# Attention over graphs: softmax rows normalised after the product with V instead of before it

### Which function is being tuned?

```python
q, k, v = heads(x @ Wq), heads(x @ Wk), heads(x @ Wv)
sim = einsum('bhid,bhjd->bhij', q, k) * 64 ** -0.5
sim = where(mask[:, None], sim, very_negative)
attn = softmax(sim, axis=-1)
out = einsum('bhij,bhjd->bhid', attn, v)
x = layernorm(x + heads_joined(out) @ Wo + bo)
# layer 1: h = layernorm(x) * gamma + beta, q, k, v = split(h @ w_qkv.T),
# mask | eye, the same attention, x = layernorm(x + out @ w_out.T + b_out)
```

### What does the change do?

The probabilities are no longer normalised. The two planes are made of 2^15 times the plain exponentials, with a constant as scale, so that one instruction covers the 512 columns of a head; the scale tasks are gone, and one reciprocal instruction serves a pair of heads. SyncE writes the reciprocals of a pair to DRAM (512 elements of four bytes) and reads them back with two transfers, each spread over 64 partitions. VectorE multiplies the attended rows by them while it takes them out of the bank into a new tile; ScalarE and GpSimd make the rounded part and the rest from that tile, and the bank is free after VectorE's read. The undoing of the scale of layer 1's V moves into the rows of the output weights, and q1, k1, v1 and o1 are split in later steps. All orders and the assignment of banks are new, and layer 1's tasks of one graph reach one step further back. Every buffer of one head's or pair's probabilities, planes and turned planes stays as it was.

```diff
 PE_ORDER = (
-    ("xt", -1), ("scores", 1, 0, -3), ("proj", 1, 5, -3), ("proj", 1, 3, -3), ("scores", 1, 1, -3),
-    ("proj", 0, 1, -1), ("pv", 1, 1, -4), ("pv", 0, 0, -2), ("pv", 0, 1, -2), ("pv", 1, 2, -4),
-    ("scores", 1, 2, -3), ("wo", 0, -2), ("proj", 0, 0, -1), ("proj", 1, 4, -3), ("scores", 1, 3, -3),
-    ("pv", 1, 3, -4), ("proj", 0, 2, -1), ("ht", -2), ("scores", 0, 0, -1), ("wo", 1, -4), ("scores", 0, 1, -1),
-    ("proj", 1, 1, -2), ("proj", 1, 0, -2), ("proj", 1, 2, -2), ("pv", 1, 0, -3),
+    ("xt", -1), ("proj", 1, 4, -4), ("scores", 0, 0, -2), ("proj", 0, 1, -1), ("ht", -3), ("proj", 0, 0, -1),
+    ("scores", 0, 1, -2), ("pv", 1, 3, -5), ("pv", 1, 0, -4), ("proj", 1, 1, -3), ("proj", 1, 0, -3),
+    ("proj", 1, 3, -3), ("proj", 1, 5, -3), ("proj", 1, 2, -3), ("scores", 1, 0, -3), ("pv", 0, 0, -2),
+    ("pv", 1, 1, -4), ("scores", 1, 1, -3), ("pv", 0, 1, -2), ("pv", 1, 2, -4), ("scores", 1, 2, -3), ("wo", 1, -5),
+    ("wo", 0, -2), ("proj", 0, 2, -1), ("scores", 1, 3, -3),
 )
...
 DVE_ORDER = (
+    ("max", 1, 3, 0, -4), ("max", 1, 3, 1, -4), ("xt_lo", -1), ("ot", 1, 2, -5), ("p2", 1, 2, 0, -4),
+    ("max", 0, 0, 0, -2), ("proj_lo", 1, 4, -4), ("max", 0, 0, 1, -2), ("proj_lo", 0, 2, -2), ("p2", 1, 2, 1, -4),
+    ("p2", 0, 0, 0, -2), ("max", 0, 1, 0, -2), ("ot", 1, 3, -5), ("recip", 0, 0, -2), ("max", 0, 1, 1, -2),
+    ("p2", 0, 0, 1, -2), ("stats", 1, -6), ("proj_lo", 1, 1, -3), ("p2", 0, 1, 0, -2), ("recip", 1, 2, -4),
+    ("recip", 0, 1, -2), ("ot", 1, 0, -4), ("p2", 0, 1, 1, -2), ("proj_lo", 1, 0, -3), ("aggr", 1, -6),
+    ("proj_lo", 1, 3, -3), ("p2", 1, 3, 0, -4), ("proj_lo", 1, 5, -3), ("max", 1, 0, 0, -3), ("max", 1, 0, 1, -3),
+    ("ot", 0, 0, -2), ("p2", 1, 3, 1, -4), ("proj_lo", 1, 2, -3), ("max", 1, 1, 0, -3), ("max", 1, 1, 1, -3),
+    ("recip", 1, 3, -4), ("ot", 0, 1, -2), ("p2", 1, 0, 0, -3), ("ot", 1, 1, -4), ("p2", 1, 0, 1, -3),
+    ("max", 1, 2, 0, -3), ("max", 1, 2, 1, -3), ("p2", 1, 1, 0, -3), ("y", 1, -5), ("y", 0, -2),
+    ("recip", 1, 0, -3), ("stats", 0, -2), ("recip", 1, 1, -3), ("aggr", 0, -2), ("p2", 1, 1, 1, -3),
 )
...
 SP_ORDER = (
+    ("nin", 1, 3, -5), ("turn", 1, 1, 0, -4), ("nin", 1, 0, -4), ("turn", 0, 0, 0, -2), ("nout", 0, 0, -2),
+    ("turn", 1, 1, 1, -4), ("turn", 0, 0, 1, -2), ("turn", 0, 1, 0, -2), ("turn", 1, 2, 0, -4), ("nin", 0, 0, -2),
+    ("nout", 0, 1, -2), ("turn", 0, 1, 1, -2), ("turn", 1, 2, 1, -4), ("nout", 1, 2, -4), ("nin", 0, 1, -2),
+    ("nin", 1, 1, -4), ("turn", 1, 3, 0, -4), ("store", -6), ("nout", 1, 3, -4), ("turn", 1, 3, 1, -4),
+    ("load_x", 0), ("turn", 1, 0, 0, -3), ("nin", 1, 2, -4), ("nout", 1, 0, -3), ("load_adj", 0),
+    ("nout", 1, 1, -3), ("turn", 1, 0, 1, -3),
 )
...
 FIRST = -max(user[-1] for user in ACT_ORDER)
-SPLITS = {FIRST: ("q0", "k0", "v0"), FIRST + 1: ("o0", "q1", "k1", "v1", "o1")}
-W_NAMES = SPLITS[FIRST] + SPLITS[FIRST + 1]
+LATER = max(FIRST, *(-user[-1] for user in PE_ORDER if user[:3] == ("scores", 0, 0))) + 1
+SPLITS = {FIRST: ("q0", "k0"), FIRST + 1: ("o0",)}
+SPLITS[LATER] = SPLITS.get(LATER, ()) + ("q1", "k1", "v1")
+SPLITS[LATER + 1] = ("o1",)
+W_NAMES = ("q0", "k0", "v0", "o0", "q1", "k1", "v1", "o1")
 STEPS = GRAPHS - min(user[-1] for order in (PE_ORDER, ACT_ORDER, DVE_ORDER, POOL_ORDER, SP_ORDER) for user in order)
...
-        scales = [[sb(f"scales{n}_{i}", [P, 2, CH]) for i in range(PAIRS[n])] for n in range(2)]
+
+        norms = [[sb(f"norms{n}_{i}", [P, NODES]) for i in range(2)] for n in range(2)]
+        ot = [[sb(f"ot{n}_{i}", [P, NODES]) for i in range(PAIRS[n])] for n in range(2)]
...
+        rows = [[nc.dram_tensor(f"rows{n}_{i}", (2, CH, P), f32).ap() for i in range(PAIRS[n])] for n in range(2)]
...
             if name == "pv":
-                return ot_lo_done[at[0]], pair_count(at[0], g, at[1])
+                return ot_done[at[0]], pair_count(at[0], g, at[1])
...
+            def rows_out(layer, pair, g):
+                sp.wait_ge(recip_done[layer], pair_count(layer, g, pair))
+                if g:
+                    sp.wait_ge(norms_done[layer][pair], 32 * g)
+                sp.dma_start(rows[layer][pair].rearrange("a c p -> p (a c)"),
+                             rsums[layer][pair][:].rearrange("p a c -> p (a c)"),
+                             allow_slow_non_contiguous=True).then_inc(rows_done[layer][pair], 16)
+
+            def norms_in(layer, pair, g):
+                sp.wait_ge(rows_done[layer][pair], 16 * (g + 1))
+                if before := earlier(layer, g, pair, 2):
+                    sp.wait_ge(ot_done[layer], pair_count(layer, *before))
+                for hh in range(2):
+                    sp.dma_start(norms[layer][pair % 2][hh * HEAD:(hh + 1) * HEAD, :],
+                                 rows[layer][pair][hh:hh + 1].rearrange("a c p -> a (c p)").broadcast_to([HEAD, NODES])
+                                 ).then_inc(norms_done[layer][pair], 16)
...
             def exponentials(layer, pair, hh, g, t):
                 act.wait_ge(max_done[layer], head_count(layer, g, pair, hh))
                 if g:
-                    act.wait_ge(recip_done[layer], head_count(layer, g - 1, pair, hh))
+                    act.wait_ge(recip_done[layer], pair_count(layer, g - 1, pair))
                 if last := last_user(t, E_USERS, E_BANK, "exp", layer, pair, hh):
                     (_, before, *at), of = last
                     act.wait_ge(p2_done[before], head_count(before, of, *at))
...
                 e.then_inc(exp_done[layer], 1)
 
             def first_plane(layer, pair, hh, g):
-                act.wait_ge(scale_done[layer], head_count(layer, g, pair, hh))
+                act.wait_ge(exp_done[layer], head_count(layer, g, pair, hh))
                 if before := earlier(layer, g, pair, 2):
                     act.wait_ge(turn_done[layer][before[1]][hh], 16 * (before[0] + 1))
-                for ic in range(CH):
-                    a = nc.scalar.activation(planes[layer][pair % 2][:, hh, ic, 0, :],
-                                             e_bank(layer, pair, hh)[:, ic * NODES:(ic + 1) * NODES], ACT.Copy,
-                                             scale=scales[layer][pair][:, hh, ic:ic + 1])
-                a.then_inc(p1_done[layer], 1)
+                nc.scalar.activation(planes[layer][pair % 2][:, hh, :, 0, :],
+                                     e_bank(layer, pair, hh)[:].rearrange("p (c j) -> p c j", c=CH), ACT.Copy,
+                                     scale=PLANE).then_inc(p1_done[layer], 1)
 
             def attended_hi(layer, pair, g):
-                act.wait_ge(pv_done[layer], pair_count(layer, g, pair))
+                act.wait_ge(ot_done[layer], pair_count(layer, g, pair))
                 if g:
                     act.wait_ge(wo_done[layer], g)
-                if layer and g == 0:
-                    act.wait_ge(v_back_done, 1)
-                nc.scalar.activation(ot_hi[layer][:, pair, :], bank_of("pv", layer, pair)[:, 0:NODES], ACT.Copy,
-                                     scale=v_back[:, pair:pair + 1] if layer else 1.0 / PLANE).then_inc(ot_hi_done[layer], 1)
+                nc.scalar.activation(ot_hi[layer][:, pair, :], ot[layer][pair][:],
+                                     ACT.Copy).then_inc(ot_hi_done[layer], 1)
...
+            def unscale_rows():
+
+                dve.wait_ge(scale_turned, 16 * PAIRS[1])
+                nc.vector.reciprocal(v_back[:], v_column[:]).then_inc(v_back_done, 1)
+                dve.wait_ge(v_back_done, 1)
+                dve.wait_ge(w_loaded["o1"], 16)
+                for c in range(PAIRS[1]):
+                    o = nc.vector.tensor_scalar(w_raw["o1"][:, c, :], w_raw["o1"][:, c, :], v_back[:, c:c + 1], None, ALU.mult)
+                o.then_inc(w_scaled, 1)
...
-            def reciprocals(layer, pair, hh, g):
-                dve.wait_ge(exp_done[layer], head_count(layer, g, pair, hh))
-                nc.vector.reciprocal(rsums[layer][pair][:, hh, :],
-                                     sums[layer][pair][:, hh, :]).then_inc(recip_done[layer], 1)
-
-            def plane_scale(layer, pair, hh, g):
-                dve.wait_ge(recip_done[layer], head_count(layer, g, pair, hh))
-                nc.vector.tensor_scalar(scales[layer][pair][:, hh, :], rsums[layer][pair][:, hh, :], PLANE, None,
-                                        ALU.mult).then_inc(scale_done[layer], 1)
+            def reciprocals(layer, pair, g):
+                dve.wait_ge(exp_done[layer], head_count(layer, g, pair, 1))
+                if g:
+                    dve.wait_ge(rows_done[layer][pair], 16 * g)
+                nc.vector.reciprocal(rsums[layer][pair][:], sums[layer][pair][:]).then_inc(recip_done[layer], 1)
 
             def plane_rest(layer, pair, hh, g):
                 dve.wait_ge(p1_done[layer], head_count(layer, g, pair, hh))
                 i = pair % 2
-                for ic in range(CH):
-                    o = nc.vector.scalar_tensor_tensor(
```

(126 more changed lines are left out.)

16 lines of the change are left out of this document (5 added, 11 removed).

### Where does the old version spend its time?

One profiled execution on the slowest core, in us unless ns is written; L12 is line 12 of the kernel. 1 busy time (PEld: TensorE's weight loads), 2 busy tenths in 40 slices (PEclk: granted clock), 3 DMA queues, 4 the chain that ended last, 5 costly groups with the idle time before them and its releaser, 6 DMA issues.

```text
span 1055.3 us, 31014 instructions
## 1 busy us (share of the span) xinstructions
PE 979.6 (93%) x9606; PEld 864.8 (82%) x9606; DVE 998.5 (95%) x3862; ACT 943.9 (89%) x2889; POOL 577.6 (55%) x904
## 2 busy tenths in 40 slices
PE   4499999999999999999999999999999999999874
PEld 3488888888888888888888888888888888888764
DVE  6589999999999999999999999999999999999973
ACT  3489999999999999999999999999999999999972
POOL 1245555665555666555556655555665555566532
PEclk9699999999999999999999999999999999999997
DMA  5346676776767677666667866676686776667643
GB/s 154 53 73 109 117 123 119 121 141 122 114 124 124 122 121 139 113 121 120 128 116 123 141 119 119 121 126 117 121 140 123 115 127 120 119 121 130 118 92 71
DMA packets 435043, 124.99 MB, mean 118 GB/s; under 512 B 415936, under 2 KB 434112, under 8 KB 434880
## 3 DMA queue, kind: packets, MB, share of 16 engines
q1 hardware_dynamic: 434880, 123.00, 65.4%
HBM read 13.90 MB, written 8.39 MB: 21 GB/s over the span
## 4 chain that ended last, share of the span: by engine, by line
DVE 61%; PE 15%; ACT 14%; issue 9%; DMA 1%; POOL 0%; ACTq 0%; SPq 0%; DVEq 0%; POOLq 0%
DVE probs L646 17%; DVE planes L666 17%; ACT planes L525 6%; DVE ot_lo L673 5%; ACT bank L514 5%; PE bank L337 4%; DVE scales L659 3%; DVE v L621 3%; PE bank L339 3%; PE bank L338 3%; PE bank L378 3%; PE bank L354 2%; DVE rsums L654 2%; DVE x_in L682 2%; DVE xt_lo L611 2%
## 5 line engine op out<-in xcount | busy, mean ns | idle before, releaser
L514 ACT ACTIVATE bank<-probs,negmax 128x256 f32<-128x256 f32 x768 | 367.5, 482 | 16.9 <-DVE negmax L646 13.0
L525 ACT ACTIVATE planes<-bank,scales 128x256 f16<-128x256 f32 x768 | 320.4, 476 | 41.7 <-DVE scales L659 39.4
L666 DVE SCALAR_TENSOR_TENSOR planes<-bank,scales,planes 128x256 f16<-128x256 f32 x768 | 330.3, 474 | 7.3 <-ACT planes L525 4.4
L646 DVE CUSTOM_DVE_ANT_0 probs<-bank,mask 128x256 f32<-128x256 f32 x768 | 287.2, 413 | 6.0 <-PE bank L354 5.7
L378 PE MATMUL bank<-turned,v 128*64 128x256 f16 x2816 | 180.3, 276 | 15.2 <-issue 10.5
L378 PEld LDWEIGHTS bank<-turned,v 128*64 128x64 f16 (+1 forms) x2816 | 146.6, 110 | 37.0 <-issue 25.8
L514 ACT ACTIVATION_READ_ACCUMULATOR bank<-probs,negmax 128x1 f32 x768 | 154.0, 201 | 0.0
L354 PE MATMUL bank<-k_hi,q_hi 64*128 64x256 f32 x768 | 131.3, 328 | 16.4 <-DVE negmax L646 9.5
L337 PE MATMUL bank<-xt_hi,w_hi_k 128*128 128x256 f32 x384 | 115.8, 302 | 10.6 <-DVE xt_lo L611 10.6
L337 PE MATMUL bank<-w_hi_o,ot_hi 128*128 128x256 f32 x384 | 116.0, 302 | 9.7 <-DVE ot_lo L673 7.1
L354 PEld LDWEIGHTS bank<-k_hi,q_hi 64*128 64x128 f32 x768 | 77.5, 185 | 57.6 <-issue 47.8
(11 more groups left out here) (98 smaller groups left out, 2685.0 us busy)
## 6 DMA issues: line engine op xcount, KB each, us to landing
x_in<-in_x SPq DMA_DIRECT2D x32, 256.0 KB, 3.1
out<-x SPq DMA_DIRECT2D x32, 256.0 KB, 2.3
turned<-planes SPq DMA_TRANSPOSE x384, 3.3
adj_in<-in_adj SPq DMA_DIRECT2D x32, 64.0 KB, 2.6
probs<-in_L_gnn_w_qkv SPq DMA_DIRECT2D x2, 512.0 KB, 7.8
turned<-in_L_gnn_w_qkv SPq DMA_DIRECT2D x1, 512.0 KB, 4.6
turned<-in_L_gnn_w_out SPq DMA_DIRECT2D x1, 512.0 KB, 9.1
probs<-in_L_gnn_Wq SPq DMA_DIRECT2D x1, 256.0 KB, 3.2
```

Source lines behind the costliest of these rows:

```text
L514: e = nc.scalar.activation(e_bank(layer, pair, hh)[:, ic * NODES:(ic + 1) * NODES], probs[layer][pair % 2][:, hh, ic, :], ACT.Exp, bias=ne ...
L525: a = nc.scalar.activation(planes[layer][pair % 2][:, hh, ic, 0, :], e_bank(layer, pair, hh)[:, ic * NODES:(ic + 1) * NODES], ACT.Copy, sc ...
L646: m = nc.vector.tensor_tensor_reduce(out=probs[layer][pair % 2][:, hh, ic, :], in0=s_ps[hh][:, ic * NODES:(ic + 1) * NODES], in1=mask[laye ...
L666: o = nc.vector.scalar_tensor_tensor(planes[layer][i][:, hh, ic, 1, :], e_bank(layer, pair, hh)[:, ic * NODES:(ic + 1) * NODES], scales[la ...
```

### How fast was the old version?

| | |
|---|---|
| time, median of 3 runs | 1059.64 us (1057.72 to 1068.8) |
| profiled execution | 1057.38 us, span 1055.3 us |
| busy: VectorE | 998.5 us (95%) |
| busy: TensorE | 979.6 us (93%), weight loads 864.8 us |
| busy: ScalarE | 943.9 us (89%) |
| busy: GpSimd | 577.6 us (55%) |
| DMA queue of SyncE | 434880 packets, 65.4% of 16 engines |
| chain that ended last | VectorE 61%, TensorE 15%, ScalarE 14%, issue 9%, DMA 1% |
| VectorE, 512 columns out of a bank into float16 (L621) | 671 ns |
| ScalarE, 512 columns out of a bank into a V plane (L491) | 596 ns |
| VectorE, reciprocals of the row sums (L654) | 59.4 us in 384 |
| GpSimd, 256-column sum of two tiles (L744) | 735 ns |
| from issue to landing, one transpose | 3.3 us |

### What happened to the run time?

Slower: a run takes 111.6% more time than it did.

The kernel after takes 2246.07 us (median of 4 runs, 2245.12 to 2251.38) against 1059.69 us for the kernel before: ratio 2.116, 95% interval 2.106 to 2.127. That is 1186 us longer, on the other side of the forecast and far outside its range. The profiled execution has a span of 2243.4 us.

The account below looks back on a forecast made before the run. The prediction took TensorE to become the limit at about 30.0 us a graph: 32 times 30.0 plus 66 for filling and draining plus 2 us gave 1028, and a little unhidden waiting made it 1032 us, range 1006 to 1068.

Parts of the forecast that it names:

- TensorE as the new limit: Whole kernel: TensorE, its work untouched, replaces VectorE as the engine that sets the pace, at about 30.0 us a graph.
- the price of this write: Reciprocal writes to DRAM, 512 of four bytes a pair: priced at the mean 25 ns a packet.
- VectorE falls from 31 to about 25 us a graph: VectorE: fewer small instructions and wider planes take about 6 us a graph off its 30.87 us busy time.
- the scale instructions: VectorE: the twelve small scale instructions of a graph go, saving 2.9 us a graph.
- halving the reciprocals: VectorE: half of the twelve reciprocals of a graph go, saving 0.9 us.
- the wider planes: VectorE: 24 instructions of 256 columns become 12 of 512, from 10.3 to 8.2 us a graph.
- ScalarE 26.5 us, GpSimd 4.4 us more a graph: ScalarE falls to 26.5 us a graph by wider first planes; GpSimd gains six subtractions, 4.4 us on top of 18.4.
- its changes of shape fall from 16 to 13: TensorE: switches between 64-row scores and 128-row products fall from 16 to 13 a graph, saving 0.6 us.
- such waits: Whole kernel: a little unhidden waiting raises the sum from 1028 to 1032 us.
- Filling and draining stay near 66 us: Pipeline's start and end: one stage more but lighter engines leave the cost near 66 us.
- The DMA side: DMA engines: writes, load and issues add about 6 us a graph, still under 30; writes twice as dear give 1085 us.
- The spread reads and added issues: DMA queue: each pair adds a broadcast load and three issues to the same queue; no separate time given.

### Why was the prediction wrong?

The forecast was 1032 us, from TensorE as the new limit; the measured time is 2246.07 us. **The main cause of the loss of 1186 us is the writing of the reciprocals to DRAM as 512 elements of four bytes, with the elements of neighbouring partitions next to each other.** With the spread reads taken away and these writes kept the kernel took 2056.45 us; with each of the same 512 elements placed 512 bytes from the next it took 1182.35 us, 874 us less; and with the whole kernel kept, but each partition's four values written as one run of 16 bytes, 1320.01 us, 926 us less. The step of the forecast that failed is the price of this write: it was put at 0.8 us of the 16 DMA engines a transfer and took 7.0.

How it works on the time: after each such write the 16 DMA engines are held. In the filling, with the engines almost empty, 11.3 us pass from its issue to the read that waits for it, against 2.2 us with 16-byte runs. Over the whole kernel the DMA queue's records come to 2102 us of 16 engines (93.7% of the span), and to 796 us (62.1% of 1282.0) with the 186 repeated writes left out: 7.0 us for each. In the steady part the DMA engines are busy all the time and set the pace: 0.97 from 300 to 2000 us, at 68.9 us a graph from store to store. Counted in the kernel's time, the 186 writes cost 945 us where nothing reads them back (2056.45 less 1111.51 without either transfer), 5.1 us each; the rest of the 7.0 us was time in which the DMA engines had been free. All transfers share the engines, so the transposes land after 9.4 us instead of 3.3, and ScalarE waits 873 us for plane buffers that they have not yet read.

Point by point:

- *VectorE falls from 31 to about 25 us a graph.* Right in direction, too large. With both transfers taken away for all graphs but the first, VectorE is busy 860.1 us instead of 998.5, 4.3 us a graph less, not 6. The plane's rest in one instruction of 512 columns was sized well (682 ns against 0.68 us). The small instructions were oversized, because their records overlap those of their neighbours: VectorE's records before add up to 1286 us of durations in 998.5 us of busy time. Counted by how much each lengthens the busy time, the scale instructions (238 ns each) made up 2.0 us a graph and not 2.9, halving the reciprocals gave 0.3 and not 0.9, and the wider planes 2.2 against 2.1.
- *ScalarE 26.5 us, GpSimd 4.4 us more a graph.* Right: 849.7 us over 32 graphs is 26.6 us, and GpSimd went from 577.6 to 710.4 us, 4.2 us a graph.
- *TensorE becomes the limit at 30.0 us a graph, as its changes of shape fall from 16 to 13.* The first half is right when the two transfers are gone: TensorE is 67% of the chain, VectorE 7%. The 16 and 13 are right as well, but as a count of all changes between projections, scores and attended products; scores border on something else 12 times in both orders. The price holds for each kind, 0.20 us or more from start to start where nothing is waited for. The gain did not come: the stores of that run leave every 31.2 us (from 206.0 to 953.8 us, 24 graphs), where the kernel before stored every 30.8 us (136.6 to 967.4 us, 27 graphs). This is TensorE's timeline in that run, scores giving way to the output product, with two steps of 0.2 us:

```profile
551.36 0.28 PE L390 MATMUL bank<-k_lo,q_hi 64*128 64x256 f32 x2
551.48 0.28 PE L390 MATMUL bank<-k_hi,q_lo 64*128 64x256 f32 x2
551.69 0.39 PE L373 MATMUL bank<-w_hi_o,ot_hi 128*128 128x256 f32 x1
551.91 0.28 PE L374 MATMUL bank<-w_lo_o,ot_hi 128*128 128x256 f32 x1
```

  What three fewer changes save (0.6 us) is lost again in waits. TensorE was idle 14.9 of 700 us before (200 to 900 us), 0.7 us a graph, and 33.3 of 650 us in that run (250 to 900 us), 1.6 us a graph. In the same timeline the last products of one pair's scores start at 547.12 us, and before the attended product that follows TensorE stands idle for 1.26 us:

```profile
547.12 0.29 PE L390 MATMUL bank<-k_hi,q_lo 64*128 64x256 f32 x2
548.66 2.19 PE L414 MATMUL bank<-turned,v 128*64 128x256 f16 x32 [1.26 <-issue]
```

  TensorE's waits from 250 to 900 us in that run (us in total, times, longest):

```profile
PE bank L414 <- issue: 22.3, 31, 1.8
PE bank L373 <- POOL ot_lo L802: 9.8, 8, 1.5
```

  The view names no releaser for the first row, but the trace has one: all 38 of the attended products' waits of more than 0.1 us in this stretch end 0.09 us after a DMA has landed, and the transposes are the only DMA that this product waits for. The second row is the output product waiting for the rest that GpSimd now makes (736 ns; VectorE took 411 to 465). The forecast held 4 us for such waits in the whole kernel.

- *Filling and draining stay near 66 us.* Wrong. In the run with both transfers for the first graph only, the first output is stored at 206.0 us, before at 136.6 us: 69 us later, of which about 31 us is the one step more that the pipeline has; the rest is in part the first graph's own four-byte writes. The next 27 graphs take 9 us more than before, and from the 28th store to the end it takes 23 us less (65.1 against 87.9): together 55 us, the difference of the two spans. So the forecast would have missed low by 80 us even without the DMA loss.
- *The DMA side: 512 writes of four bytes at the mean 25 ns a packet, 6 us of 16 engines a graph, still under 30.* This is the step that failed. The mechanism was named, as the strongest way to a slower end, with late transposes and 1085 us if a write were twice as dear; the term was mis-sized. At 25 ns a packet one transfer of 512 elements is 0.8 us of 16 engines; by the queue's records it took 7.0 us, nearly nine times as much. That is 42 us for six pairs, beside some 22 us of transposes and loads, so the DMA engines and not TensorE set the pace. The mean came for the most part (610 of 690 us) from the transposes' packets of 256 bytes, which go from on-chip memory to on-chip memory.
- *The spread reads and added issues: not priced.* With the repeated writes gone and the reads kept the kernel took 1286.15 us, 175 us above the run with neither. The DMA engines are 63% busy there and transposes land in 3.3 us, while SyncE's issuing makes 23% of the chain that ended last. That 384 issues of 0.59 us in one fixed order, and attended banks that come free only after the read, are what costs here is read from the chain and not shown by a run of its own.
- *TensorE's clock.* Not in the forecast. In the kernel after it was granted 0.73 on average, in the kernel before 0.98, and the attended product's instructions took 412 ns instead of 276. In the kernel after TensorE is busy for only 56% of the span. The low clock goes with the waits and is not the origin of the loss: with the same TensorE work and the reciprocals written in runs of 16 bytes the granted clock is 0.92.

The Trainium skill, page "DMA: Bandwidth & Descriptors", section "Specifications", states that below 512 bytes a transfer does a read-modify-write. A price that went by size alone would be the same for all writes of four bytes, and the runs agree with that only in part: 186 transfers with each write in a place of its own cost the kernel 71 us in all, those side by side 945 us. The Trainium skill says in the section "Rules for kernel authors" of the same page that a pattern whose last dimension is not contiguous becomes one descriptor for each element; the trace agrees, with 108096 more packets of four bytes (98304 of them the elements of the 192 writes).

What stays open: whether the price comes from several engines meeting in one small block of DRAM, from the number of writes that fall on one block in turn, or from the stretch of DRAM that a transfer covers (2 KB side by side, 256 KB with 512 bytes between). Runs of 16 bytes of 128 partitions also lie side by side in 2 KB and cost only 34 us, so the small stretch alone is not enough. Placements between 4 and 512 bytes were not tried.

### What carries over to other kernels?

A transfer's bytes do not give its price: here the smallest transfer, 2 KB, was the dearest. Look at the last dimension on the DRAM side, and when 128 partitions would each write single elements next to one another, give each partition one contiguous run or keep the elements apart. The data must then be put in order on the way back or by an engine, and no run here did that: the 16-byte runs were read back in an order that does not fit the rows, the spaced elements were not read back at all. A mean packet time should only be carried over to packets of the same size, target and placement, and one dear transfer is paid by all others that share the DMA engines. Small instructions should be priced by how much they lengthen their engine's busy time, not by their own length. Before taking a gain from the engine that sets the pace, price each transfer that replaces its work, in DMA time and in the issuing engine's fixed order.

### What did the runs show of the hardware?

- 2 KB written to DRAM as 512 adjacent elements of four bytes took 11.3 us to the dependent read on nearly idle engines; as 128 runs of 16 bytes, 2.2 us.
- One such transfer held the DMA engines for 7.0 us of 16 engines by the queue's records (2102 less 796 us over 186 transfers).
- The cost is not in the small packets' own records (mean 18 ns) but in those of the packets behind them: a transpose's packets of 256 bytes went from a mean of 24 to 67 ns, with the median at 18 ns in both kernels and 6530 instead of 494 packets longer than 1 us.
- The same 512 elements 512 bytes apart in DRAM, or 32 bytes apart in on-chip memory, landed in a median of 2.4 and 2.1 us and left the transposes at 3.3 us.
